# Products on a constant between TensorE's own work, from the last full turn to the first expert tile

**Profile.** One profiled execution on the slowest core, in us unless ns is written; L12 is line 12 of the kernel. 1 busy time (PEld: TensorE's weight loads), 2 busy tenths in 40 slices (PEclk: granted clock), 3 DMA queues, 4 the chain that ended last, 5 costly groups with the idle time before them and its releaser, 6 DMA issues.

```text
span 1186.6 us, 29307 instructions
## 1 busy us (share of the span) xinstructions
PE 1030.6 (87%) x8496; PEld 900.7 (76%) x8497; DVE 821.2 (69%) x2271; ACT 541.8 (46%) x1368; POOL 409.6 (35%) x365
## 2 busy tenths in 40 slices
PE   4589898989989998998999989898654999999993
PEld 3478787878878887877888878787533888888883
DVE  6456767667676767767676676766677777777782
ACT  2234535344363544436354453534552555555551
POOL 1313243341424324242442424334111444444443
PEclk8699999989999899999989999998866999999997
DMA  5110101101010110101011010110742444444442
GB/s 184 63 32 1 41 28 43 45 18 40 18 40 27 49 40 18 40 27 34 32 41 40 18 40 27 44 36 20 272 164 82 74 74 72 74 72 72 75 73 31
DMA packets 45423, 65.79 MB, mean 55 GB/s; under 512 B 6960, under 2 KB 37696, under 8 KB 45008
## 3 DMA queue, kind: packets, MB, share of 16 engines
q1 hardware_dynamic: 31376, 46.90, 12.5%
q0 software_dynamic: 13440, 17.97, 9.2%
q10 hardware_dynamic: 576, 0.53, 0.1%
HBM read 41.90 MB, written 23.48 MB: 55 GB/s over the span
## 4 chain that ended last, share of the span: by engine, by line
PE 48%; DVE 24%; issue 11%; POOL 7%; ACT 6%; DMA 2%; DVEq 1%; POOLq 0%; SPq 0%
PE psum L536 40%; DVE R L1020 3%; ACT pr L1532 3%; POOL rstd L1722 3%; PE psum L899 3%; DVE nmx L1081 2%; PE psum L553 2%; DVE stats L963 2%; POOL rot_a L1727 2%; DVE pT L1093 2%; PE psum L880 2%; DVE xn L972 2%; DMA out<-yo,yi 1%; POOL veps L1720 1%; PE psum L718 1%
## 5 line engine op out<-in xcount | busy, mean ns | idle before, releaser
L1807 POOL DMA_INDIRECT out<-yo,yi x72 | 111.5, 1549 | 171.5 <-DVE yi L1420 100.1
L1532 ACT ACTIVATE pr<-psum,nmx 128x256 f32<-128x256 f32 x256 | 118.7, 487 | 70.9 <-DVE nmx L1081 70.9
L1743 POOL TENSOR_TENSOR ctx_l<-ctx_raw,ctx_h 128x1024 fp32r<-128x1024 f32 x16 | 38.0, 2374 | 252.7 <-ACT ctx_h L1518 229.6
L536 PE MATMUL psum<-w,xT 128*128 x432 | 120.3, 415 | 0.5 <-issue 0.5
L536 PE MATMUL psum<-w,hT 128*128 x864 | 120.2, 289 | 0.4 <-issue 0.4
L1081 DVE TENSOR_REDUCE nmx<-psum 128x2 f32<-128x512 f32 x128 | 79.5, 685 | 40.9 <-PE psum L536 40.9
L536 PEld LDWEIGHTS psum<-w,hT 128*128 128x128 f32 x864 | 106.9, 189 | 1.0 <-issue 0.8
L536 PEld LDWEIGHTS psum<-w,xT 128*128 128x128 f32 x432 | 77.5, 192 | 16.9 <-issue 2.1
L1766 POOL DMA_INDIRECT slot_in<-xn,posu x64 | 64.9, 1014 | 57.4 <-DVE posu L1197 40.3
L718 PE MATMUL psum<-ident,pr 128*128 128x128 f32 x512 | 79.9, 322 | 2.8 <-ACT pr L1532 2.8
L1720 POOL TENSOR_SCALAR veps<-mv 128x2 f32<-128x2 f32 x48 | 14.3, 297 | 184.7 <-DVE mv L967 179.3
(11 more groups left out here) (204 smaller groups left out, 2613.1 us busy)
## 6 DMA issues: line engine op xcount, KB each, us to landing
xt<-slot_in SPq DMA_DIRECT2D x72, 130.0 KB
ctx_raw<-in_ctxT SPq DMA_DIRECT2D x16, 512.0 KB, 3.3
w<-in_ew SPq DMA_DIRECT2D x16, 512.0 KB, 6.8
xa<-in_x SPq DMA_DIRECT2D x16, 256.0 KB, 3.7
out<-xc SPq DMA_DIRECT2D x16, 256.0 KB, 2.2
mrow<-in_maskrow SPq DMA_DIRECT2D x16, 128.0 KB, 3.6
bias<-in_eb SPq DMA_DIRECT2D x1, 2048.0 KB, 7.1
out<-yo,yi POOLq DMA_INDIRECT x72
```

What stands on the lines that cost most here:

```text
L536: return nc.tensor.matmul(o, l, r, start=first, stop=last)
L1532: ins = A.activation(pr[:, h, :], xbank(n)[:, g * T:(g + 1) * T], ACT.Exp, bias=nmx[:, t, h:h + 1], accum_out=rsum[:, t, h:h + 1])
L1743: G.tensor_tensor(ctx_l[:].rearrange("p c s -> p (c s)"), ctx_raw[:].rearrange("p c s -> p (c s)"), ctx_h[:].rearrange("p c s -> p (c s)") ...
L1807: G.indirect_dma_start(out[:, :], bass.IndirectOffsetOnAxis(ap=yi[:, k:k + 1], axis=0), yo[:, k, :], None, compute_op=ALU.add).then_inc(ad ...
```

**Old kernel.**

| what | before |
|---|---|
| median of three runs | 1186.57 us |
| the profiled execution's own time | 1188.39 us |
| its span | 1186.6 us |
| TensorE busy | 1030.6 us (87%) |
| VectorE busy | 821.2 us (69%) |
| ScalarE busy | 541.8 us (46%) |
| mean granted clock of TensorE, share of full | 0.927 |
| last output product of phase one ends | 871.9 us into the span |
| transposes of the first expert tile begin | 904.74 us |
| TensorE busy, 840 to 905 us | 30.3 us of 65 |
| TensorE busy, 920 to 1160 us | 239.1 us of 240 |

**Reference program.**

```python
x = x + attn(layernorm(x))                        # retention, 8 heads, gate, projection
x = x + xattn(ctx_2048, layernorm(x), mask, mask) # 8 heads, softmax, output product
t = layernorm(x).reshape(b * f, d)
logits = silu(t @ rw1 + rb1) @ rw2 + rb2
vals, idx = top_k(logits, 2)
w = softmax(masked, axis=1)                       # -inf where not among the two
eh = silu(einsum('td,edh->teh', t, ew1) + eb1)
eo = einsum('teh,ehd->ted', eh, ew2) + eb2
x = x + t + einsum('te,ted->td', w, eo)
```

**Change tried.** TensorE gets small products in fixed numbers at fixed places of turn B (`last`) and turn B+1 (`end`), and 90 of them after the signal that phase one is over. Each multiplies the 128x128 identity by itself and writes the first 128 columns of bank 0, which nobody reads before it is written anew. In turn B TensorE first waits until the last reader of that bank is through.

```diff
+            def keep_clock(n):
+
+                for _ in range(n):
+                    mm(rbank(0)[:, 0:P], ident[:], ident[:], True, True)
+
             def turn(i, r, x, z):
 
                 j, k = i - 1, i - 2
+                last = x and not r
+                end = not r and not x
+                if last: pe.wait_ge(*r_read(B - 1, R_GT))
+                if end: keep_clock(40)
                 if r: r_xt(i)
                 if x: x_v(j, 0)
                 if x: x_y(j)
                 if z: z_t3(k)
                 if r: r_qk(i)
+                if end: keep_clock(4)
                 if z: z_r1(k, 0)
+                if last: keep_clock(12)
                 if x: x_t2(j)
                 if z: z_r1(k, 1)
...
+                if last: keep_clock(8)
                 if x: x_scores(j, 0)
...
+                if end: keep_clock(16)
                 if z: z_lg(k)
                 if r: r_scores(i, R_TRIOS[0])
+                if last: keep_clock(7)
                 for h in range(4):
                     if x: x_probs(j, 0, h)
+                    if last: keep_clock(3)
+                if end: keep_clock(14)
                 if z: z_rank(k)
                 if r: r_scores(i, R_TRIOS[1])
+                if last: keep_clock(7)
                 if x: x_scores(j, 1)
+                if last: keep_clock(12)
...
                 for h in range(4):
                     if x: x_probs(j, 1, h)
+                    if last: keep_clock(3)
...
                 elif x: pe.drain().then_inc(x_filled, 1)
+                if last: keep_clock(16)
                 if x: x_out(j, 0)
...
             turn(B, False, True, True)
             turn(B + 1, False, False, True)
             pe.drain().then_inc(phase1, 1)
+            keep_clock(90)
```

**Estimate beforehand.** A chain through TensorE, ScalarE and VectorE, not TensorE's throughput, was taken as the bound; 1.9 us from the two last turns plus some 0.9 us at the first expert tiles gave 2.8 us, so 1183.8 us, range 1181.4 to 1185.8.

**Effect.** Slower: a run takes 0.9% more time than it did.

| | before | after |
|---|---|---|
| median of five runs | 1185.77 us (1185.66 to 1186.6) | 1196.98 us (1193.74 to 1199.51) |
| ratio after to before, 95% interval | | 1.009 (1.007 to 1.011) |
| span of the profiled execution | 1186.6 us | 1196.4 us |
| mean granted clock | 0.927 | 0.952 |
| TensorE busy | 1030.6 us, 8496 products | 1072.1 us, 8996 products |

The kernel became 11.2 us slower, 0.9%. The clock did what the change asks for, as the page after shows: the first line is TensorE's busy share in 40 slices, the second its granted clock.

The account below looks back on a forecast made before the run.

Parts of the forecast that it names:

- The step that failed: Router products in the last turns: about 0.12 us each at full clock, and a constant product should cost the same.
- Everything worked out from that price: Idle gaps: 40 products take 4.7 of 5.62 us, the 90 take 10.6 of 14.78 us, other groups fit.
- The way to the other side: All groups: 0.24 us per product as the clock isn't lifted, the 90 overrun by 6 us, 1193 us; chance of slower 0.05.
- The gain in the two last turns: Turns B and B+1: about 0.2 us in the first, 1.9 us claimed for both together.
- The cap on the second: Turn B+1: VectorE's weight halves end 0.93 us before it takes the router's result, so 0.9 us counts there.
- The clock's fall in the rest of the gap: Before the first expert tile: the 90 leave some 4 us idle, in which the clock was expected to fall again.
- A held clock: First expert tiles: would save about 2.4 us; chance one in three, counted as some 0.9 us.
- the turn with the cross attention: Turn B: small gain of about 0.2 us, as the chain goes by VectorE's maxima and copies and ScalarE's exponentials.
- the router's turn: Turn B+1: 0.9 us from the transposes and first router product, about 0.8 us from the second product.

**Why the prediction was wrong.**

The forecast was 1183.8 us, 1181.4 to 1185.8, faster with a chance of 0.60 and slower with one of 0.05; measured were 1196.98 us against 1185.77.

**The main cause: a constant product is two TensorE instructions and costs 0.227 us at full clock, twice the price that its places can bear, so TensorE came late to its real work.** The number that shows it: with each product made a transpose, which is one instruction of 0.114 us, at the same places and counts, the kernel took 1183.28 us against 1186.42 us before (ratio 0.9976, 0.9961 to 0.999) in place of the 11.2 us of loss.

- **The step that failed** is "about 0.12 us each; a constant product should cost the same". The 0.12 us was the mean of one row's instructions, and it was right for an instruction. But the source makes four products where the row counts eight of them (two tiles of rows, two chunks of depth), and so a product was 0.24 us. The row that was read shows it, in its count. The transposes are the exception: four in the source, x4 in the row. Of the Trainium skill, the page "FP8 and Floating Point Precision", section "TensorE Precision Notes", says that true FP32 takes four passes through the array. The traces agree: a product of 256 columns with f32 operands is two instructions of 0.23 us (16 in 3.69 us), 0.46 us in all, and one whose operands the source declares fp32r is one instruction of 0.12 us (six of the cross attention's output product in 0.72 us from start to start), a quarter of it.
- **Everything worked out from that price fell with it.** The 40 ahead of the last transposes were to take 4.7 us of 5.62 us idle, and took 9.10 us. The 90 were to take 10.6 us of 14.78 us, and took 20.36 us. From the output product of the last full sequence to the router's last transposes the kernel took 6.35 us longer: 3.21 us by the groups around scores, probabilities and the output of the last sequence (the output product of that last sequence begins 40.18 us behind the one before it, and began 36.97 us behind it), 3.14 us between there and the last transposes, where the 40 stand. The 90 then delayed the first tile by 5.8 us (31.34 us from the router's last transposes to the first tile, against 25.56 us with the 90 left out). With the 90 alone left out the kernel took 1190.59 us, and with the 90 alone kept 1193.72 us, against 1186.42 us before.
- **The way to the other side had the price and not the reason.** The forecast named as its strongest rival 0.24 us for a product "because the clock isn't lifted", with groups that overrun and 1193 us. In the changed kernel the clock was 1.00 in every window of 5 us between 830 and 920 us, and the product cost 0.227 us at full clock.
- **The gain in the two last turns was right in kind and a little small.** Forecast were 0.2 us in the turn with the last cross attention and 1.7 us in the router's. With transposes it is 0.84 us (44.88 against 45.72 us) and 1.68 us (25.56 against 27.24 us). The term that was mis-sized is the first. The cap on the second, VectorE's five weight halves of 5.76 us behind which the router's result has to wait, is there. With transposes the first router product ended 3.41 us behind the start of the last transposes, where it had ended 5.64 us behind it, 2.2 us sooner; VectorE's idle time of 0.94 us ahead of the result went to none, and no more of it could count there.
- **The clock's fall in the rest of the gap was right, its worth was not.** With 90 transposes TensorE was idle for 4.18 us ahead of the first tile, and the clock was at half (0.50 from 900 to 905 us). A held clock was to save 2.4 us at the first tiles. In the changed kernel it was held, and from the first tile to the first product of the fourth it took 10.63 us in place of 11.67: 1.0 us. At full clock TensorE meets other waits there, 0.96 us for VectorE's low part of the rows and 1.66 us for the load of the third tile, which before were hidden behind slow products.
- **That the kernel with transposes gains 3.1 us where 2.8 us were forecast is in part luck.** The forecast was 0.2, 1.7 and 0.9 us for the turn with the cross attention, the router's turn and the first tiles; the trace shows 0.84, 1.68 and 0.17 us. One term was too small and one too large.
- That constant traffic disturbs the other engines is not what cost the time: the kernel with transposes has 250 constant instructions in the same places, half of the changed kernel's 500, and where by disturbance half of the loss would have stayed (1191 us) it took 1183.28 us.

**What to carry to other kernels.**

Price a filler by what the source issues, not by the mean of a row: divide the row's time by the number of products in the source, and check that the counts agree, for an f32 product may be two instructions where a transpose is one. A fill of fixed length on an in-order engine is free only up to the gap; past it each nanosecond is a delay of the next real piece, so fill short of the shortest gap, and look at the brackets of idle time ahead of the real work: when they are gone, it overruns. A faster clock ahead of a busy engine is worth what that engine has free, here 0.94 us of 2.2, and at the start of a pipeline what its waits allow, here 1.0 us of the 2.4 us that were forecast.

**What the runs showed of the hardware that was not expected.**

Transposes in f32 keep the clock up: through a run of 90, from 884.96 to 895.27 us, it was 0.95 and then 1.00, where 4.18 us of idle time behind them let it fall to 0.92 and 0.50. Of the Trainium skill, the page "TensorE: Matmul & The Clock Gate", section "Part 4: PE-mode transpose", says that the full clock doesn't engage for transpose mode. The windows of the kernel with transposes differ, and the measurement decides. The clock also rose again in that work: it was 0.71 from 880 to 885 us, after 1.85 us of idle time, and 0.95 and 1.00 in the two windows behind, in which TensorE did nothing but f32 transposes. While it was low TensorE did transposes and five small bf16 products, so the rise is not shown for transposes alone. These are the two windows in which it fell and rose:

```profile
880.00:885.00 5.00, 4.01 (x28) 3.86 (x28) 4.51 (x24) 0.20 (x1) 0.00 (x0) 0.71 0.00 0
885.00:890.00 5.00, 5.00 (x44) 5.00 (x45) 4.48 (x16) 0.00 (x0) 2.77 (x3) 0.95 0.42 141
```

One step at the start of the kernel comes in two lengths. GpSimd's first power for the group norm took 6.63 us in the profiled executions of the kernel before, of the changed one and of the one with transposes without the 90, and 4.89 us in those of the kernels with all 250 transposes, with the products without the 90, and with the 90 products alone. From the chains of waits of the kernel before and of the one with all transposes, one row each:

```profile
48.94 6.63 POOL grt L1731
```

```profile
49.43 4.89 POOL grt L1752
```

The three long ones reach the output product of the last full sequence at 831.8 to 832.0 us, the three short ones at 828.5 to 829.1 us. All of that is ahead of the change, in code that none of these kernels touches. The step itself accounts for 1.74 us of the 2.7 to 3.5 us between these; where the rest comes from was not followed. It goes along with a spread of some 3 us between executions, and is why the stretches above are measured from a mark and not from the span's start. What makes the step long was not tried, nor whether it accounts for all of the spread of 5.8 us among the runs of the changed kernel.
